# RWKV, cross-attention and quantised linear layer on eight cores: no dummy transposes at the start, output projection on unsplit fp32 operands, gate's exponential kept in PSUM, norms ahead of score maxima

## The chip, the cores and the metric

The kernel runs on the 8 cores of one Trainium2 chip. Each core works on one batch element alone; no core waits for another. The metric is the device time of the slowest core in microseconds. The profile shows one execution, on the slowest of its cores (core 2).

## What is computed

For a batch of 8 sequences of 512 tokens and 512 channels, three pre-norm residual layers:

```python
xs = shift(x);  xk, xv, xr = x*tm_m + xs*(1 - tm_m)          # after layernorm
K, V, R = xk @ Wk.T, xv @ Wv.T, xr @ Wr.T                    # fp32, 512 x 512
# per channel, over time (stabilised by running maxima):
#   y = (e1*aa + e2*v) / (e1*bb + e2);  aa, bb decay and take up exp(k)*v, exp(k)
x = x + (sigmoid(R) * y) @ Wo.T
# cross attention: 16 heads of 32 on 77 context tokens, then relu feed-forward
o = softmax(q @ keys.T / sqrt(32)) @ values
x = x + (relu(o @ W1 + b1) @ W2 + b2)
# int8 linear layer: rows quantised to int8, weight int8
x = x + (x_q @ wq.T) * x_scale * w_scale + bias              # after layernorm
```

## The kernel before

Each engine has its own instruction list, written by hand; waits between engines are semaphores. Nothing is reordered at build time, so the order of the code is the order in each engine's queue. Five queues take part: TensorE, VectorE, ScalarE, GpSimd and SyncE, which issues all DMAs.

The recurrence is cut into 8 units n: h = n // 4 is the half of 256 tokens, d = n % 4 the block of 128 channels. For a unit, TensorE's `project(n)` gives K, V and R with 4 fp32 matmuls each into PSUM (bank_s; two buffers by n % 2). A record of the trace is half an fp32 matmul: an fp32 matmul appears as two. VectorE then runs `maxima` (a scan of running maxima, tile pp), `key_gaps` (eb), and, in the loop's next turn, `recurrence` (two scans into sums, and den) and `quotient`, which multiplies den by 1 + exp(-R) and takes the reciprocal. ScalarE's `unit_steps` and `gate` do the exponentials and copies; GpSimd's `gaps`, `weigh_values`, `numerator` and `result` do the rest, up to rw, the gated result. VectorE's loop turn n issues maxima and key gaps of unit n + 1 and then recurrence and quotient of unit n.

The output projection `output(h)` multiplies rw with wo. Matmuls outside the projections work on operands split in two fp32r parts, hi (rounded by ScalarE) and lo (the rest), with three products: hi x hi, lo x hi, hi x lo. So rw_hi comes from ScalarE's `round_mixed`, rw_lo from VectorE's `split_mixed`, one loop turn after rw, and wo_hi and wo_lo from `round_weights` and `split_weights` at n = 2. output(0) stands between project(5) and project(6): first blocks 0 to 2 of both token tiles, then block 3 of both. output(1) stands after scores(0,0).

After unit 4, VectorE adds output(0) to x (`add_mixed`) with its statistics and normalises both tiles; TensorE transposes them, makes `queries(0)`, and `scores(h, s)` fill all four banks of bank_s. The softmax of a tile of 128 tokens is: `highest` (maxima over keys, and offset), ScalarE's `exponentials` for the first 8 heads, `shift` on VectorE and one more exponential for the other 8, `invert`, `first_probabilities`. Then `attend(0)` begins with transposes of the probabilities (L387). The rest of the kernel (attention, `hidden`, `mlp`, quantised layer) follows.

At the start TensorE does 18 transposes of the identity (`keep_clock`), transposes the normalised first half (`mix_transposes(0)`), does 4 more identity transposes, and then `context_keys`, which waits for the DMAs of ctxT, wk and bk (ctx_loaded). The second group of transposes, `mix_transposes(1)` (L281 into bank_r), stands within project(1).

## Time and profile before

| quantity | value |
|---|---|
| median of 3 runs | 185.23 us (184.82 to 186.09) |
| the profiled execution | 185.51 us |
| its span on the slowest core | 183.3 us (176.7 to 183.3 over the cores) |
| TensorE busy, share of span | 161.8 us, 88% |
| VectorE busy | 131.9 us, 72% |
| ScalarE busy | 93.0 us, 51% |
| GpSimd busy | 105.8 us, 58% |
| mean granted TensorE clock, cores | 0.957 to 0.980 |

The span is from the first to the last instruction of one core; the device time of the execution is 2.2 us longer. A busy share is an average over stages with different limits. The granted clock is 1.00 at 2.4 GHz and 0.50 at 1.2 GHz; where a row covers both, it is their mean. Durations of TensorE's records are latencies and overlap.

### The profile page before, as it was taken

The numbers are of one execution on the slowest core, as the hardware profiler recorded it, in microseconds if no ns is written. First come the engines' busy times: TensorE is split into PE (matmuls) and PEld (weight loads), VectorE is DVE, ScalarE is ACT, GpSimd is POOL, SyncE is SP. The second block draws the span as 40 slices with busy tenths as digits, with TensorE's granted clock in tenths as the row PEclk, the third lists the DMA queues.
The fourth block names the chain that finished last, engine by engine and source line by source line (L and its number), as shares of the span: only waits on it lengthen the run. The fifth ranks groups of instructions, "written<-read, shape, count | busy, mean of one in ns | idle before, by whom it ended". The sixth has DMA issues, their size and how long they took to land.

```text
span 183.3 us, 2797 instructions; the slowest of 8 cores (176.7 to 183.3 us)
## 1 busy us (share of the span) xinstructions
PE 161.8 (88%) x960; PEld 136.0 (74%) x960; DVE 131.9 (72%) x235; ACT 93.0 (51%) x242; POOL 105.8 (58%) x121
## 2 busy tenths in 40 slices
PE   6859999999946998898884999999999999999960
PEld 6659889888825687787542975999887589989550
DVE  2580189999999789999889985964666374009894
ACT  7243256297266108265194757969632748511510
POOL 1270677889367898486829996050831155323491
PEclk9999999999995799999999999999999999999998
DMA  4899989995000000002930020000000000000005
GB/s 118 173 300 262 260 206 274 222 290 223 4 0 0 0 0 0 0 0 76 383 116 0 0 63 2 0 4 0 0 0 0 4 0 0 4 0 0 0 19 210
DMA packets 13436, 14.71 MB, mean 80 GB/s; under 512 B 1776, under 2 KB 8688, under 8 KB 13424
## 3 DMA queue, kind: packets, MB, share of 16 engines
q1 hardware_dynamic: 13424, 14.56, 27.8%
q8 instruction: 7, 0.11, 0.3%
q14 instruction: 5, 0.04, 0.1%
HBM read 13.51 MB, written 1.05 MB: 79 GB/s over the span
## 4 chain that ended last, share of the span: by engine, by line
PE 47%; DVE 33%; issue 8%; DMA 4%; ACT 3%; SPq 2%; POOL 1%; DVEq 0%; POOLq 0%; ACTq 0%
PE bank_s L295 8%; PE bank_m L422 4%; DVE den L621 4%; PE bank_m L423 4%; PE bank_m L424 4%; DMA bk<-in_bk 4%; PE bank_r L462 4%; PE bank_r L461 4%; PE bank_r L460 4%; DVE den L618 3%; PE bank_r L303 3%; DVE sums L603 3%; DVE pp L583 3%; PE bank_s L396 2%; PE bank_s L387 2%
## 5 line engine op out<-in xcount | busy, mean ns | idle before, releaser
L295 PE MATMUL bank_s<-xm,w_mix 128*128 128x256 f32 x192 | 44.6, 393 | 0.0
L295 PEld LDWEIGHTS bank_s<-xm,w_mix 128*128 128x128 f32 x192 | 37.9, 199 | 5.4
L1175 POOL TENSOR_TENSOR h_lo<-ht,h_hi 128x512 fp32r<-128x512 f32 x8 | 10.6, 1329 | 18.5 <-ACT h_hi L999 18.3
L1086 POOL TENSOR_TENSOR rstd<-vareps,neghalf 128x1 f32<-128x1 f32 x12 | 8.0, 664 | 19.4 <-DVE vareps L542 19.4
L422 PE MATMUL bank_m<-oT_hi,w_hi 128*128 128x256 f32 x64 | 18.3, 285 | 0.0
L424 PE MATMUL bank_m<-oT_hi,w_lo 128*128 128x256 f32 x64 | 17.9, 280 | 0.0
L423 PE MATMUL bank_m<-oT_lo,w_hi 128*128 128x256 f32 x64 | 17.9, 280 | 0.0
L886 ACT ACTIVATE k<-bank_s 128x256 f32<-128x256 f32 x8 | 3.1, 384 | 29.0 <-DVE eb L589 29.0
L621 DVE RECIPROCAL den<-den 128x256 f32<-128x256 f32 x8 | 14.0, 1753 | 0.3
L958 ACT ACTIVATE prob<-bank_s,offset 128x77 f32<-128x77 f32 x32 | 9.9, 337 | 6.5 <-DVE offset L671 6.5
L422 PEld LDWEIGHTS bank_m<-oT_hi,w_hi 128*128 128x128 f32 x64 | 12.1, 189 | 0.8 <-issue 0.8
L423 PEld LDWEIGHTS bank_m<-oT_lo,w_hi 128*128 128x128 f32 x64 | 12.0, 188 | 0.0
L327 PE MATMUL bank_r<-wo_hi,rw_hi 128*128 128x512 f32 x16 | 7.7, 483 | 4.8 <-DVE rw_lo L632 4.8
L424 PEld LDWEIGHTS bank_m<-oT_hi,w_lo 128*128 128x128 f32 x64 | 12.0, 187 | 0.0
L462 PE MATMUL bank_r<-w_lo,h_hi 128*128 128x512 f32 (+1 forms) x32 | 11.7, 366 | 0.0
L461 PE MATMUL bank_r<-w_hi,h_lo 128*128 128x512 f32 (+1 forms) x32 | 11.7, 365 | 0.0
L460 PE MATMUL bank_r<-w_hi,h_hi 128*128 128x512 f32 (+1 forms) x32 | 11.7, 365 | 0.0
L709 DVE TENSOR_TENSOR x<-x,bank_r 128x512 f32<-128x512 f32 x3 | 2.1, 685 | 13.0 <-PE bank_r L462 13.0
L971 ACT ACTIVATE probT<-bank_s 77x512 f32<-77x512 f32 x12 | 6.7, 589 | 9.1 <-PE bank_s L387 9.1
L1161 POOL TENSOR_TENSOR w_lo<-w_raw,w_hi 128x512 fp32r<-128x512 f32 x8 | 10.5, 1346 | 0.0
L551 DVE BATCH_NORM_STATS2 stats<-x 128x6 f32<-128x512 f32 x11 | 7.6, 691 | 3.0 <-DMA x<-in_x 2.8
L583 DVE TENSOR_TENSOR_SCAN pp<-decay,bank_s 128x256 f32<-128x256 f32 x4 | 2.7, 684 | 9.7 <-PE bank_s L295 9.7
(173 smaller groups left out, 472.0 us busy)
## 6 DMA issues: line engine op xcount, KB each, us to landing
w_raw<-in_xW SPq DMA_DIRECT2D x2, 2048.0 KB, 15.8
x<-in_x SPq DMA_DIRECT2D x4, 256.0 KB, 4.7
w_mix<-in_WkT SPq DMA_DIRECT2D x4, 256.0 KB, 6.5
w_mix<-in_WvT SPq DMA_DIRECT2D x4, 256.0 KB, 6.8
w_mix<-in_WrT SPq DMA_DIRECT2D x4, 256.0 KB, 6.2
wo<-in_WoT SPq DMA_DIRECT2D x1, 1024.0 KB, 9.0
wq_raw<-in_xWq SPq DMA_DIRECT2D x1, 1024.0 KB, 11.9
wk<-in_xWk SPq DMA_DIRECT2D x1, 768.0 KB, 6.5
```

The costliest lines, as they stand in the source:

```text
L295: last = nc.tensor.matmul(bank_unit(m, n % 2), w_mix[:, m, c, d * P:(d + 1) * P], xm[:, h, m, c, :], start=(c == 0), stop=(c == NC - 1))
L422: nc.tensor.matmul(out, w1_hi[:, c, cols], oT_hi[:, c, :], start=(c == 0), stop=False)
L423: nc.tensor.matmul(out, w1_hi[:, c, cols], oT_lo[:, c, :], start=False, stop=False)
L424: last = nc.tensor.matmul(out, w1_lo[:, c, cols], oT_hi[:, c, :], start=False, stop=(c == NC - 1))
L460: nc.tensor.matmul(bank[:, cols], h_hi[:, e, r], w2_hi[:, e, cols], start=(e == 0), stop=False)
L461: nc.tensor.matmul(bank[:, cols], h_lo[:, e, r], w2_hi[:, e, cols], start=False, stop=False)
L462: last = nc.tensor.matmul(bank[:, cols], h_hi[:, e, r], w2_lo[:, e, cols], start=False, stop=(e == NF - 1))
L583: nc.vector.tensor_tensor_scan(pp[:, d, 1 + h * TT:1 + (h + 1) * TT], decay[:, d:d + 1].to_broadcast([P, TT]), bank_unit(K, q), first, ALU ...
L621: nc.vector.reciprocal(den[:], den[:]).then_inc(inv_ready, 1)
L958: last = nc.scalar.activation(prob[:, s, head], bank_s[:, c, col:col + M], ACT.Exp, scale=SCALE, bias=offset[:, s, head:head + 1], accum_o ...
L1161: nc.gpsimd.tensor_tensor(w1_lo[:, i, cols], w1_raw[:, i, cols], w1_hi[:, i, cols].bitcast(F32), ALU.subtract).then_inc(w1_ready, 1)
L1175: nc.gpsimd.tensor_tensor(h_lo[:, 2 * i:2 * i + 2, :], ht[:, i % H_SLOTS], h_hi[:, 2 * i:2 * i + 2, :].bitcast(F32), ALU.subtract).then_in ...
```

## The change

1. The 18 and 4 identity transposes at the start are gone (16 near the end stay). bk's DMA is issued ahead of ctxT and wk, and counts to the small tensors, for which ScalarE waits before its first exponential; `context_keys` waits for ctxT and wk only.
2. The output projection takes rw and wo as they are, in fp32: 8 matmuls of 512 columns per half in place of 24. All work that made rw_hi, rw_lo, wo_hi and wo_lo is gone from ScalarE and VectorE.
3. ScalarE writes exp(-R) back into R's PSUM bank instead of into an SBUF tile er; VectorE's gate multiply reads it there. So the next project into that bank, and scores(0,0), wait for gated_ready (the multiply) where they waited for R's copy. The last reciprocal goes to a PSUM bank too.
4. After the last unit, VectorE does both residual adds with statistics and both normalisations of tiles 2 and 3 ahead of the shift of tile 0 and the score maxima of tile 1. TensorE does the transposes of the second half and the last value product ahead of scores(0,1). ScalarE rounds all four parts of w1 ahead of the first exponentials. GpSimd's second half of w1_lo waits until the norms are done.

```diff
-START_ROUNDS, MIX_ROUNDS, END_ROUNDS = 18, 4, 16
+START_ROUNDS, MIX_ROUNDS, END_ROUNDS = 0, 0, 16
...
-            for dst, src in ((decay_log, "W"), (bonus, "U"), (tm, "tm")):
+            for dst, src in ((decay_log, "W"), (bonus, "U"), (tm, "tm"), (bk, "bk")):
                 sp.dma_start(dst[:], a[src]).then_inc(small_loaded, 16)
...
-            sp.dma_start(bk[:], a["bk"]).then_inc(ctx_loaded, 16)
...
                 for m in which:
-                    need(pe, copied[V if m == K else m], n - 1)
+                    need(pe, gated_ready if m == R else copied[V], n - 1)
...
-                            pe.wait_ge(rw_lo_ready, NC * h + d + 1)
-                            nc.tensor.matmul(bank_r[s][:], rw_hi[:, h, d, r], wo_hi[:, d, :], start=(d == 0), stop=False)
-                            nc.tensor.matmul(bank_r[s][:], rw_lo[:, h, d, r], wo_hi[:, d, :], start=False, stop=False)
-                            last = nc.tensor.matmul(bank_r[s][:], rw_hi[:, h, d, r], wo_lo[:, d, :], start=False,
+                            pe.wait_ge(rw_ready, NC * h + d + 1)
+                            last = nc.tensor.matmul(bank_r[s][:], rw[:, h, d, r], wo[:, d, :], start=(d == 0),
                                                     stop=(d == NC - 1))
...
-                    for m in (K, V, R):
-                        pe.wait_ge(copied[m], UNITS)
+                    pe.wait_ge(copied[V], UNITS)
+                    pe.wait_ge(gated_ready, UNITS)
...
             context_values(range(ND - 1))
-            scores(0, 1)
             transposes(1)
             context_values(range(ND - 1, ND))
+            scores(0, 1)
             queries(1)
...
-                nc.vector.scalar_tensor_tensor(out=den[:], in0=er[:, q], scalar=1.0, in1=den[:], op0=ALU.add, op1=ALU.mult
+                nc.vector.scalar_tensor_tensor(out=den[:], in0=bank_unit(R, q), scalar=1.0, in1=den[:], op0=ALU.add, op1=ALU.mult
                                                ).then_inc(gated_ready, 1)
...
-                if n == UNITS - 1:
-                    split_mixed(n - 1)
                 quotient(n)
-                if 0 < n < UNITS - 1:
-                    split_mixed(n - 1)
...
-                if n == 2:
-                    split_weights(wo, wo_hi, wo_lo, wo_hi_ready, 0, wo_ready, range(NC))
             last_result()
-            split_mixed(UNITS - 1)
             highest(0, 0)
-            add_mixed(SUB)
-            shift(0, 0)
-            statistics(1, SUB)
-            add_mixed(LAST)
-            statistics(1, LAST)
+            for g in range(SUB, NS):
+                add_mixed(g)
+                statistics(1, g)
             for g in range(SUB, NS):
                 normalize(1, g)
+            shift(0, 0)
+            split_x(1)
             highest(0, 1)
-            split_x(1)
             shift(0, 1)
...
-                need(act, gated_ready, n - 1)
-                nc.scalar.activation(er[:, q], bank_unit(R, q), ACT.Exp, scale=-1.0).then_inc(copied[R], 1)
+                nc.scalar.activation(bank_unit(R, q), bank_unit(R, q), ACT.Exp, scale=-1.0).then_inc(copied[R], 1)
```

VectorE's queue from the last unit's recurrence on, as it stood before (pp to x are the tiles named above; rw_lo is the low part of the gated result, prob the softmax tile, mv and vareps the norm's statistics):

```order
L603 SCALAR_TENSOR_TENSOR sums<-bank_m,sums,eb 128x256
L606 SCALAR_TENSOR_TENSOR sums<-bank_m,sums,kv 128x256
L611 TENSOR_TENSOR den<-e,sums 128x256
L632 TENSOR_TENSOR rw_lo<-rw,rw_hi 128x256
L618 SCALAR_TENSOR_TENSOR den<-er,den 128x256
L621 RECIPROCAL den<-den 128x256
L627 TENSOR_TENSOR rw<-num,den 128x256
L632 TENSOR_TENSOR rw_lo<-rw,rw_hi 128x256
L667 TENSOR_REDUCE smax<-bank_s 128x16
L671 TENSOR_SCALAR offset<-smax 128x16
L642 TENSOR_TENSOR x<-x,bank_r 128x512
L680 TENSOR_TENSOR prob<-bank_s,smax 128x308 x2
```

The same place of VectorE's queue after the change:

```order
L596 SCALAR_TENSOR_TENSOR sums<-bank_m,sums,eb 128x256
L599 SCALAR_TENSOR_TENSOR sums<-bank_m,sums,kv 128x256
L604 TENSOR_TENSOR den<-e,sums 128x256
L614 SCALAR_TENSOR_TENSOR den<-bank_s,den 128x256
L617 RECIPROCAL bank_m<-den 128x256
L623 TENSOR_TENSOR rw<-num,bank_m 128x256
L658 TENSOR_REDUCE smax<-bank_s 128x16
L662 TENSOR_SCALAR offset<-smax 128x16
L633 TENSOR_TENSOR x<-x,bank_r 128x512
```

Both rw_lo rows are gone, the gate multiply reads bank_s in place of er, and nothing but the two residual adds with their statistics and norms follows until the shift of tile 0 (prob<-bank_s,smax), which stood right behind the first add.

TensorE's queue around the second transposes, before (the rows ahead are output(1); bank_s<-keys are scores(0,1)):

```order
L329 MATMUL bank_r<-wo_lo,rw_hi 128x512
L312 MATMUL bank_r<-wv,ctxT 77x512 x2
L374 MATMUL bank_s<-keys_hi,q_hi 128x308
L375 MATMUL bank_s<-keys_hi,q_lo 128x308
L376 MATMUL bank_s<-keys_lo,q_hi 128x308
```

TensorE's queue at that place after the change:

```order
L322 MATMUL bank_r<-wo,rw 128x512 [waits rw_ready,q_lo_ready]
L322 MATMUL bank_r<-wo,rw 128x512 [waits rw_ready] x7
L307 MATMUL bank_r<-wv,ctxT 77x512 [waits x1_ready,wv_loaded]
L307 MATMUL bank_r<-wv,ctxT 77x512
L335 MATMUL bank_m<-ident,xn 128x128 [waits rw_ready,xn_ready]
L335 MATMUL bank_m<-ident,xn 128x128 x7
L307 MATMUL bank_r<-wv,ctxT 77x512
L367 MATMUL bank_s<-keys_hi,q_hi 128x308 [waits first_exp_ready,s_read]
```

The transposes of the normalised second half (bank_m<-ident,xn) and the third value product now stand ahead of the scores of tile 1, and the output projection is 8 matmuls instead of 24.

## Rows read from the trace of the kernel before

**Rows 1.** Busy time by stretch: stretch, length, engines' busy time (records), clock, DMA share, GB/s.

```profile
27.42:50.50 23.08, 23.08 (x112) 20.44 (x111) 22.55 (x36) 14.00 (x35) 17.51 (x24) 1.00 0.72 202
50.50:63.37 12.87, 8.65 (x26) 5.92 (x26) 11.60 (x18) 6.71 (x18) 9.60 (x13) 0.73 0.00 0
83.13:84.89 1.76, 1.76 (x12) 1.76 (x13) 1.76 (x5) 1.76 (x3) 0.75 (x1) 1.00 0.00 0
106.64:183.30 76.66, 69.75 (x518) 58.64 (x516) 45.14 (x84) 38.98 (x98) 32.97 (x27) 0.99 0.05 18
```

The engines of these rows are, in order, TensorE's matmuls, its weight loads, VectorE, ScalarE, GpSimd.

**Rows 2.** Timeline of TensorE at the start, core 2: start, us, engine, line, operation.

```profile
11.28 5.40 PE L303 MATMUL bank_r<-ctxT,wk 128*128 128x77 f32 x24 [1.87 <-DMA bk<-in_bk]
16.48 11.11 PE L295 MATMUL bank_s<-xm,w_mix 128*128 128x256 f32 x40
27.42 1.04 PE L281 MATMUL bank_r<-ident,xn 128*128 128x128 f32 x8
```

**Rows 3.** The same timeline on core 6.

```profile
9.58 2.90 PE L303 MATMUL bank_r<-ctxT,wk 128*128 128x77 f32 x24 [1.50 <-DMA bk<-in_bk]
12.32 8.84 PE L295 MATMUL bank_s<-xm,w_mix 128*128 128x256 f32 x40
21.00 1.04 PE L281 MATMUL bank_r<-ident,xn 128*128 128x128 f32 x8
```

**Rows 4.** wk's DMA: issue and page's landing time on core 2; landing on core 7.

```profile
3.54 0.49 SPq L232 DMA_DIRECT2D wk<-in_xWk x1
...
wk<-in_xWk SPq DMA_DIRECT2D x1, 768.0 KB, 6.5
...
DMA to landing us min/median/max: 6.8/6.8/6.8
```

**Rows 5.** Single lines of VectorE: ns min/median/max, first and last start, forms.

```profile
L618 DVE SCALAR_TENSOR_TENSOR den<-er,den x8: 418/838/849, 30.3 to 84.6; 128x256 f32<-128x256 f32 x8
...
L658 DVE SCALAR_TENSOR_TENSOR q_lo<-bank_r,bq,q_hi x4: 472/474/474, 81.1 to 82.2; 128x256 fp32r<-128x256 f32 x4
...
L632 DVE TENSOR_TENSOR rw_lo<-rw,rw_hi x8: 359/361/950, 39.7 to 88.8; 128x256 fp32r<-128x256 f32 x8
...
L638 DVE TENSOR_TENSOR wo_lo<-wo,wo_hi x4: 678/679/1208, 47.7 to 50.0; 128x512 fp32r<-128x512 f32 x4
```

**Rows 6.** Timeline: the first two value products.

```profile
92.10 1.91 PE L312 MATMUL bank_r<-wv,ctxT 128*77 128x512 f32 x4 [0.58 <-DVE x L642]
```

**Rows 7.** Timeline around output(0), TensorE, VectorE and GpSimd.

```profile
56.42 0.80 PE L327 MATMUL bank_r<-wo_hi,rw_hi 128*128 128x512 f32 x1 [4.04 <-DVE rw_lo L632]
...
62.58 4.97 POOL L1142 TENSOR_TENSOR wq_lo<-wq_raw,wq_hi 128x512 fp32r<-128x512 f32 x4
...
63.10 0.69 DVE L642 TENSOR_TENSOR x<-x,bank_r 128x512 f32<-128x512 f32 x1 [1.07 <-PE bank_r L329]
...
64.84 0.68 DVE L642 TENSOR_TENSOR x<-x,bank_r 128x512 f32<-128x512 f32 x1
...
67.25 0.75 DVE L583 TENSOR_TENSOR_SCAN pp<-decay,pp,bank_s 128x256 f32<-128x256 f32 x1 [0.60 <-PE bank_s L295]
```

**Rows 8.** Timeline: the last reciprocal.

```profile
85.02 1.75 DVE L621 RECIPROCAL den<-den 128x256 f32<-128x256 f32 x1
```

**Rows 9.** Timeline from the residual add of tile 2 to the softmax sum of tile 1.

```profile
91.27 0.68 DVE L642 TENSOR_TENSOR x<-x,bank_r 128x512 f32<-128x512 f32 x1
...
96.36 1.48 DVE L558 TENSOR_SCALAR xn<-x,mv,rstd 128x512 f32<-128x512 f32 x1 [0.44 <-POOL rstd L1086]
...
97.75 1.43 DVE L667 TENSOR_REDUCE smax<-bank_s 128x16 f32<-128x1232 f32 x1
...
100.25 0.33 ACT L958 ACTIVATE prob<-bank_s,offset 128x77 f32<-128x77 f32 x1 [0.52 <-DVE offset L671]
...
102.67 0.76 ACT L962 ACTIVATE prob<-prob 128x616 f32<-128x616 f32 x1
...
103.92 0.79 DVE L688 TENSOR_REDUCE ssum<-prob 128x8 f32<-128x616 f32 x1
```

More of the change, by code:

```diff
@@ L94, in decoder @@
         x = sb("x", [P, NS, C])
-        (wo,), (wo_lo,) = overlay(nc, ctx, [("wo", [P, NC, C], F32)], [("wo_lo", [P, NC, C], F32R)])
+        wo = sb("wo", [P, NC, C])
         wq_hi = sb("wq_hi", [P, NC, C], F32R)
-        (w1_hi,), (wo_hi, pp) = overlay(nc, ctx, [("w1_hi", [P, NC, FF], F32R)],
-                                        [("wo_hi", [P, NC, C], F32R), ("pp", [P, NC, T + 1], F32)])
+        (pp,), (w1_hi,) = overlay(nc, ctx, [("pp", [P, NC, T + 1], F32)], [("w1_hi", [P, NC, FF], F32R)])
         (wq_raw, w1_raw), (wq_lo, w1_lo) = overlay(
@@ L129, in decoder @@
         unit = [P, 2, TT]
-        (w2_hi, qscale, qbias), (k, v, er, eb, e2, sums, num, den) = overlay(
+        (w2_hi, qscale, qbias), (k, v, eb, e2, sums, num, den) = overlay(
             nc, ctx, [("w2_hi", [P, NF, C], F32R), ("qscale", [P, C], F32), ("qbias", [P, C], F32)],
-            [("k", unit, F32), ("v", unit, F32), ("er", unit, F32), ("eb", unit, F32),
+            [("k", unit, F32), ("v", unit, F32), ("eb", unit, F32),
              ("e2", unit, F32), ("sums", [P, NC, 2, T + 1], F32),
@@ L137, in decoder @@
             [("ctxT", [P, ND, M], F32), ("wk", [P, ND, C], F32), ("wv", [P, ND, C], F32), ("bv", [P, C], F32)])
-        (h_lo,), (rw_lo,), (rw,) = overlay(nc, ctx, [("h_lo", [P, NF, TT], F32R)], [("rw_lo", [P, HALVES, NC, TT], F32R)],
-                                           [("rw", [P, HALVES, NC, TT], F32)])
+        (h_lo,), (rw,) = overlay(nc, ctx, [("h_lo", [P, NF, TT], F32R)], [("rw", [P, HALVES, NC, TT], F32)])
         bank_s = ctx.enter_context(nc.psum_tensor("bank_s", [P, 4, 512], F32))
@@ L317, in output @@
                 if h == 0:
-                    pe.wait_ge(wo_ready, NC)
+                    pe.wait_ge(wo_loaded, 16)
                 else:
@@ L336, in transposes @@
                 if h:
-                    pe.wait_ge(aa_ready, UNITS)
+                    pe.wait_ge(rw_ready, UNITS)
                 for i in range(2):
@@ L611, in recurrence, with inverse @@
                 nc.vector.tensor_tensor(den[:], e2[:, q], bb[:, h * TT:(h + 1) * TT], ALU.add).then_inc(den_ready, 1)
+            def inverse(n):
+                return bank_decay(n % 2) if n == UNITS - 1 else den[:]
             def quotient(n):
@@ L617, in quotient @@
                 dve.wait_ge(copied[R], n + 1)
-                nc.vector.scalar_tensor_tensor(out=den[:], in0=er[:, q], scalar=1.0, in1=den[:], op0=ALU.add, op1=ALU.mult
+                nc.vector.scalar_tensor_tensor(out=den[:], in0=bank_unit(R, q), scalar=1.0, in1=den[:], op0=ALU.add, op1=ALU.mult
                                                ).then_inc(gated_ready, 1)
                 dve.wait_ge(gated_ready, n + 1)
-                nc.vector.reciprocal(den[:], den[:]).then_inc(inv_ready, 1)
+                nc.vector.reciprocal(inverse(n), den[:]).then_inc(inv_ready, 1)
             def last_result():
@@ L626, in last_result @@
                 dve.wait_ge(num_ready, UNITS)
-                nc.vector.tensor_tensor(rw[:, HALVES - 1, NC - 1, :], num[:], den[:], ALU.mult).then_inc(rw_ready, 1)
-            def split_mixed(n):
-                h, d = n // NC, n % NC
-                dve.wait_ge(rw_hi_ready, n + 1)
-                nc.vector.tensor_tensor(rw_lo[:, h, d, :], rw[:, h, d, :], rw_hi[:, h, d, :].bitcast(F32), ALU.subtract
-                                        ).then_inc(rw_lo_ready, 1)
+                nc.vector.tensor_tensor(rw[:, HALVES - 1, NC - 1, :], num[:], inverse(UNITS - 1), ALU.mult
+                                        ).then_inc(rw_ready, 1)
             def split_weights(raw, hi, lo, hi_ready, before, ready, parts):
@@ L1036, in _ @@
                     weigh_difference(1)
-                    round_weights(wo, wo_hi, wo_loaded, range(NC), wo_hi_ready)
                 if n == UNITS - 1:
@@ L1220, in _ @@
                 deviations(1, g)
+            pool.wait_ge(xn_ready, 2 * NS)
             split_hidden_weights(range(2, 4))
```

26 lines of the change are left out of this document (5 added, 21 removed).

## The prediction

> **What bounds the kernel now.** The first view to read is busy time by stretch [rows 1]. From 27.4 to 50.5 us TensorE is busy for 23.08 of 23.08 us and VectorE for 22.55: both are full. From 50.5 to 63.4 TensorE is busy for only 8.65 us of 12.87, its clock at a mean of 0.73, while VectorE stays near full. From 106.6 to the end TensorE is busy for 69.75 of 76.66 us. So the attention and feed-forward half hangs on TensorE, the recurrence on VectorE, with TensorE close behind.
>
> The second view is TensorE's timeline of the start, on several cores. On core 2, the slowest, the key projection starts when bk has landed, at 11.28, and takes 5.20 us to the next row; the 40 records of the first projections take 10.94 [rows 2]. On core 6 the same two take 2.74 and 8.68 [rows 3]. That is the difference between the two clock levels: core 2 ran at 1.2 GHz until about 16.48 + 2 x (10.94 - 8.68) = 21.0 us, although it had done the 18 transposes too (the granted clock is read as 1.00 there, so the durations decide). All eight spans end 155.7 to 156.1 us after the second group of transposes starts: on core 2, 183.3 - 27.42 = 155.9; on core 6, 176.7 - 21.00 = 155.7. The start thus counts one for one, and the slowest start sets the time.
>
> **Part 1, the start.** The 22 removed transposes lie in TensorE's idle time. On core 2 they bought no clock, so there their removal costs nothing; on cores like core 6 it costs up to (5.20 - 2.74) + (10.94 - 8.68) = 4.7 us, and core 6 is 6.6 us ahead of core 2. bk moves ahead of wk. On core 2 wk was issued at 3.54 and landed 6.5 us later, at 10.0, 1.2 us ahead of bk; on core 7 it landed at 3.5 + 6.8 = 10.3 [rows 4]. One more small issue ahead costs between 0 and the 0.5 us of an issue slot. With every core cold, the slowest has 10.3 + 0.1 to 0.6, + 5.2 + 10.9 = 26.5 to 27.0 against 27.42: 0.4 to 0.9 gained, and up to 2 if the clock rises early. I take 0.7.
> **Part 2, VectorE until the sixth unit.** Three things leave its queue. The gate's multiply took 838 ns at the median, and 418 in its one short case; the form with one operand in PSUM takes 474 [rows 5] and follows at 0.41, so each unit saves 0.43, five times by 62 us: 2.2. rw_lo, 361 ns, goes too: four times by then, 0.3 each in step: 1.2. wo_lo, 4 x 0.68 with its gaps, is 3.0 [rows 5]. The sum is 6.4, plus the 0.7 of the start.
> The Trainium skill's page "SBUF — State Buffer" (SBUF: two separate sides) has it that a VectorE instruction with two SBUF inputs and a reading GpSimd one lock each other out; the trace agrees, 838 against 418. The Trainium skill's page "Perfetto Trace Analysis" (Optimizing Scalar/DVE Operations) gives VectorE about 60 ns of access on SBUF and 125 on PSUM; by that alone the move would lose 8 x 65 ns, an estimate of 0.5 us, where the rows gain 3.
>
> What is late next is TensorE. Its projections up to unit 5 end at 50.5 - 0.7 = 49.8. The wait of R for the gate's multiply (gated_ready instead of R's copy) bites at unit 4, where that multiply would end some 0.4 after TensorE arrives: 50.1. Then the output projection. No row shows an fp32 matmul with a moving side of 512 on 128 output rows; the nearest, 4 records (2 matmuls) of 128x512 [rows 6], takes 1.91 with 0.59 of it the last record's own latency, so 0.44 a record. Eight matmuls are 16 records: 7.0 us, against 24 x 0.23 = 5.6 for the split form. From below 0.427 a record (twice the 0.2135 of 104 records in 22.2 us [rows 1]) gives 6.8; from above 0.48 gives 7.7. The old wait of 4.04 us for rw_lo [rows 7] goes, as rw needs only the reciprocal and GpSimd's product. So it ends at 57.1, K and V of unit 6 at + 8 x 0.43 = 60.6, and maxima(6) starts at 60.7 where it started at 67.25 [rows 7]: 6.5 gained. The two residual adds with statistics, 1.74 each [rows 7], start at 56.3 and end at 59.8, within TensorE's time. GpSimd's wq_lo, 4.97 us [rows 7], ends near 60.6 and its two rstd near 61.7, just as the normalising asks for them; if they are late, up to 0.5 is lost.
>
> **Part 3, to the last reciprocal.** It ended at 85.02 + 1.75 = 86.77 [rows 8], 19.5 after maxima(6). Off go two gate multiplies' savings (0.9; the eighth was short already) and three rw_lo (1.0). The queries' second half then arrives later than VectorE does: + 0.6. So 60.7 + 19.5 - 1.9 + 0.6 = 78.9; call it T. T is 7.9 earlier.
>
> **Part 4, what takes it back.** scores(0,0) waits now for the gate's last multiply, since R stands in its bank: it starts at T - 1.75, where it started at 83.13, 3.6 ahead of the old T, and takes 1.76 [rows 1]: done at T. output(1) is 7.0 us: halves full at T + 6.2 and T + 7.1. The old one had 18 of 24 records done by then. So add_mixed(2), at 91.27 before [rows 9], starts at T + 6.3 = 85.2, VectorE idle some 4 us ahead of it. Two adds with statistics at 1.74 end at T + 9.8; rstd and one normalisation 1.4 together (an estimate: the last one took 1.48 with GpSimd's w_lo beside it [rows 9], which now waits for xn_ready): T + 11.2. Transposes 0.9 (1.04 with the last one's latency [rows 2]), the last value product 0.9, scores(0,1) 1.8: T + 14.8 = 93.7. The scores of the second tile, before done while VectorE still normalised, are now behind all that. From there a chain of one after the other: smax 1.43, offset 0.2, eight exponentials and a long one from 100.25 to 103.43, 3.2, then sum, reciprocal, multiply 1.9 (103.92 to the 105.8 ahead of attention) [rows 9]: 6.7 with handovers 6.9, T + 21.7 = 100.6. TensorE's queries (5.8 us) end a little before that, at T + 20.7. Attention starts at 100.7 instead of 106.64 [rows 1]: 5.9 gained. ScalarE's four w1 roundings now stand in one go ahead of the first exponentials (before two and two); the wait of VectorE for output(1) covers them, and half a microsecond too long there would cost nothing, since the first tile's exponentials are wanted only at T + 11. From attention on no instruction changes, so the gain is carried to the end; w2's DMA is issued seven us earlier and has time.
> For contention (the offset stood 1.07 between smax and exponentials once, not 0.2) and for short falls of the clock I take off 0.7. The sum is 5.2.
>
> The profiled execution took 185.51 us, 2.2 more than its span; 185.51 - 5.2 = 180.3. It lies 0.3 over the median of 185.23.
>
> **The rivals.** (A) VectorE remains the only bound and TensorE's longer fp32 matmuls hide: then all the VectorE work taken off counts, 7 x 0.43 + 8 x 0.32 + 3.0 [rows 5] and the start's 0.7: 9.3, less the 0.6 for the queries: 8.7, so 176.8. For it speaks that VectorE is the busier in [rows 1]; against it that TensorE was full beside it up to 50.5. 12%.
> (B) The clock falls in the new pauses. By the sums above I find TensorE idle for about 2.5 us ahead of scores(0,0), 2.4 ahead of the second transposes and 1 ahead of attention. After the old pause of 4.04 the clock stood at half for 12.87 x 0.27 / 0.5 = 6.9 us [rows 1, 7]; there VectorE's lateness covered it. Now TensorE-bound work stands right behind the pauses. A fall of that length costs half of it, 3.5 us. One gives 183.8: 10%. Two, 187.3, slower than before; the point from which it turns is 10.4 us at half clock more in all: 5%.
> (C) The start costs: with no early work the clock rises later than at about 21 us on the slowest core. Each us later costs 0.5; 4 us give 182.3. Core 2 rose without help from the transposes, so 8%.
> (D) The reordering gives nothing back because the softmax chain is longer still, or wo's precision path is the same length as the old one: 183.5 to 185, within 1%. 5%.
> The forecast itself has 60%, from 178.2 to 182.3.
>
> **How the numbers follow.** A change within 1% (1.85 us) is about what a measurement of this kernel cannot tell from none. Over 1% faster means below 183.4: the forecast, A, C and a part of B: 0.84. Within: the rest of B's single fall and D, 0.11. Slower by over 1%: 0.05. The range takes in A and B's single fall, and leaves out the double one and the tails: 176.5 to 184.0.
>
> **What would show it.** The key projection of every core takes over 5 us and the first 40 records near 10; the second transposes of the slowest core start at 26 to 27. The gate's multiply stands near 0.45 in all eight units. output(0) runs without a pause for 7 us and the clock dip near 55 is gone. maxima(6) near 60.7, last reciprocal ending near 79, VectorE idle for 4 us ahead of add_mixed(2), attention near 100.7. I am wrong if fp32 records of 512 take other than 0.43 to 0.48, if the clock falls between 75 and 95, or if another core's start decides.

## The result: 0.5% faster, and how the profile after reads

The changed kernel takes 184.38 us (median of 20 runs, 183.99 to 185.04), the kernel before 185.24 in the same measurement: a ratio of 0.9954 (95% interval 0.9939 to 0.9970). The forecast was 180.3 us, 5 less; 0.9 was gained. The profiled execution took 184.57 us, its slowest core (core 6) has a span of 182.6; the others have 181.1 to 182.1, and core 7 177.6. In some executions of every kernel the cores of one die run some per cent longer at a lower clock: ratios here and below leave these out and medians keep them, except that of the gate alone, whose median is over the three of eleven executions without them, and of the output projection alone, which has one such execution in eight and whose trace is read on the other die.

TensorE's timeline of core 6 in the changed kernel (start, us, engine, line, operation, count, in brackets the idle time ahead and who ended it), which answers to [rows 2, 7]:

```profile
11.46 5.40 PE L298 MATMUL bank_r<-ctxT,wk 128*128 128x77 f32 x24 [3.13 <-DMA wk<-in_xWk]
16.65 10.74 PE L290 MATMUL bank_s<-xm,w_mix 128*128 128x256 f32 x40
27.23 1.04 PE L276 MATMUL bank_r<-ident,xn 128*128 128x128 f32 x8
...
50.90 7.03 PE L322 MATMUL bank_r<-wo,rw 128*128 128x512 f32 x16
...
78.06 0.38 PE L367 MATMUL bank_s<-keys_hi,q_hi 128*128 128x308 f32 x1 [2.28 <-DVE den L614]
...
80.89 7.55 PE L322 MATMUL bank_r<-wo,rw 128*128 128x512 f32 x16
...
92.67 1.09 PE L335 MATMUL bank_m<-ident,xn 128*128 128x128 f32 x8 [2.30 <-DVE xn L551]
...
94.06 0.70 PE L367 MATMUL bank_s<-keys_hi,q_hi 128*128 128x308 f32 x1
...
105.17 1.40 PE L380 MATMUL bank_s<-ident,prob 128*77 128x128 f32 x8 [3.25 <-DVE prob L687]
...
113.68 0.38 PE L415 MATMUL bank_m<-oT_hi,w_hi 128*128 128x256 f32 x1
```

Behind the start, three pauses of more than 2 us stand in front of work that all the rest hangs on: 2.28 ahead of scores(0,0), 2.30 ahead of transposes(1), the transposes of the normalised second half, and 3.25 ahead of attention. Busy time by stretch of the same core (stretch, length, TensorE busy, clock, DMA share, GB/s) shows what two of them set off:

```profile
52.00:56.00 4.00, 4.00 (x10) 1.00 0.02 4
78.00:82.00 4.00, 3.94 (x14) 0.57 0.79 274
104.00:108.00 4.00, 2.83 (x20) 0.73 0.20 61
108.00:112.00 4.00, 4.00 (x38) 0.84 0.04 10
```

The half clock of before at 50 to 63 us [rows 1] is gone; instead the clock is at 1.2 GHz from 78.5 to 81.9 and again from 105.8 to 109.2, 3.4 us each. The expectation of the third experiment below reads them from wider stretches, as 78.2 to 81.5 and 105.1 to 109.9. Where it falls differs between the cores of this execution: cores 0 to 3 and 6 have these two falls, cores 4 and 5 the first and one at 92 to 93, behind the pause ahead of transposes(1), and core 7 only one at 89, at the same place.

VectorE's timeline of that core, which answers to [rows 7 to 9]:

```profile
57.10 0.69 DVE L633 TENSOR_TENSOR x<-x,bank_r 128x512 f32<-128x512 f32 x1 [1.68 <-PE bank_r L322]
...
61.42 0.75 DVE L576 TENSOR_TENSOR_SCAN pp<-decay,pp,bank_s 128x256 f32<-128x256 f32 x1 [0.76 <-PE bank_s L290]
...
77.49 0.42 DVE L614 SCALAR_TENSOR_TENSOR den<-bank_s,den 128x256 f32<-128x256 f32 x1
77.95 1.76 DVE L617 RECIPROCAL bank_m<-den 128x256 f32<-128x256 f32 x1
...
87.62 0.69 DVE L633 TENSOR_TENSOR x<-x,bank_r 128x512 f32<-128x512 f32 x1 [4.61 <-PE bank_r L322]
...
96.36 1.44 DVE L658 TENSOR_REDUCE smax<-bank_s 128x16 f32<-128x1232 f32 x1 [0.41 <-PE bank_s L369]
97.84 2.13 DVE L662 TENSOR_SCALAR offset<-smax 128x16 f32<-128x16 f32 x1
...
104.32 0.80 DVE L687 TENSOR_TENSOR prob<-prob,sinv 128x616 f32<-128x616 f32 x1
```

maxima(6) starts at 61.42 and not at 67.25, the last reciprocal ends at 79.71 and not at 86.77: 7.1 us ahead. Attention starts only 1.5 us ahead, at 105.17 against 106.64. So 5.6 us are lost between the two; the forecast had 2.0 of them in its own sum (7.9 ahead at the last reciprocal, 5.9 at attention). The last line to see is the offset, an operation on 16 columns: 2.13 us. GpSimd at that time, in its own timeline:

```profile
92.70 5.03 POOL L1127 TENSOR_TENSOR w_lo<-w_raw,w_hi 128x512 fp32r<-128x512 f32 x4 [0.66 <-DVE xn L551]
97.65 1.82 POOL L1189 MEMSET probT<- 128x2048 f32 x1
99.40 0.54 POOL L1191 MEMSET vals<- 128x512 f32 x1
```

The offset ends at 99.97, GpSimd's two memsets at 99.94.

From the first hidden projection on, every core of every kernel here needs 69.0 us (68.9 to 69.7), so three marks tell all: T2, the start of the second group of transposes, mix_transposes(1), at 27.42 in [rows 2]; the start of scores(0,0); and the first hidden projection. In the table the core is the slowest of the profiled execution, or one near it (of the output projection alone, the slowest of the other die); "T2 to scores" holds the recurrence, "scores to hidden" Part 4 of the forecast and attention.

| kernel | core | T2 to scores | scores to hidden | sum | median us | ratio to before |
|---|---|---|---|---|---|---|
| before | 2 | 55.7 | 31.0 | 86.7 | 185.2 | 1 |
| changed | 6 | 50.8 | 35.6 | 86.5 | 184.38 | 0.9954 |
| forecast | | 50.4 | 31.1 | 81.5 | 180.3 | |
| start restored | 0 | 50.8 | 35.6 | 86.3 | 184.80 | 0.9948 |
| start only, on before | 1 | 55.7 | 32.4 | 88.1 | 185.63 | 1.001 |
| gate only, on before | 0 | 56.0 | 32.8 | 88.8 | 186.98 | 1.0077 |
| output only, on before | 7 | 51.8 | 30.9 | 82.6 | 180.8 (one) | |
| gate back in SBUF | 6 | 51.8 | 32.8 | 84.5 | 183.09 | 0.9865 |
| order undone | 7 | 50.8 | 34.7 | 85.5 | 183.79 | 0.9878 |
| memsets early | 4 | 50.8 | 34.1 | 84.9 | 182.54 | 0.9813 |
| clock kept | 1 | 50.8 | 33.2 | 84.0 | 182.57 | 0.9826 |
| last gate unit in SBUF | 3 | 49.1 | 34.1 | 83.1 | 181.17 | 0.9769 |
| memsets and clock | 4 | 50.8 | 31.5 | 82.3 | 180.83 | 0.9739 |
| order undone, clock kept | 7 | 50.8 | 30.9 | 81.7 | 179.93 | 0.9703 |

### The profile page after: what moved, and what is told of

The parts are those of the page before. It is cut to its first block, busy times and chain, and to the rows that moved or that the text cites. A ratio compares the mean times of both kernels' runs of the same rounds, so it can differ in the third digit from the quotient of the medians.

```text
span 182.6 us, 2690 instructions; the slowest of 8 cores (177.6 to 182.6 us)
## 1 busy us (share of the span) xinstructions
PE 158.0 (87%) x922; PEld 128.9 (71%) x922; DVE 120.1 (66%) x223; ACT 88.9 (49%) x230; POOL 103.8 (57%) x121
## 4 chain that ended last, share of the span: by engine, by line
PE 65%; DVE 17%; issue 5%; ACT 5%; DMA 4%; SPq 2%; POOL 1%; DVEq 0%; POOLq 0%; ACTq 0%
PE bank_s L290 13%; PE bank_r L322 7%; PE bank_m L415 4%; PE bank_m L416 4%; PE bank_m L417 4%; DMA wk<-in_xWk 4%; PE bank_r L455 4%; PE bank_r L454 4%; PE bank_r L453 4%; PE bank_s L380 3%; PE bank_r L298 3%; PE bank_s L389 2%; PE bank_s L367 2%; PE bank_s L369 1%; DVE pp L576 1%
## 5 line engine op out<-in xcount | busy, mean ns | idle before, releaser
L322 PE MATMUL bank_r<-wo,rw 128*128 128x512 f32 x32 | 14.6, 610 | 0.0
L617 DVE RECIPROCAL den<-den 128x256 f32<-128x256 f32 x7 | 12.3, 1753 | 0.2
L322 PEld LDWEIGHTS bank_r<-wo,rw 128*128 128x128 f32 x32 | 6.4, 202 | 7.0 <-issue 6.7
L1127 POOL TENSOR_TENSOR w_lo<-w_raw,w_hi 128x512 fp32r<-128x512 f32 x8 | 10.0, 1281 | 0.7 <-DVE xn L551 0.7
L380 PE MATMUL bank_s<-ident,prob 128*77 128x128 f32 x48 | 7.2, 298 | 3.3 <-DVE prob L687 3.3
```

The lines of the kernel that those rows point to most:

```text
L322: last = nc.tensor.matmul(bank_r[s][:], rw[:, h, d, r], wo[:, d, :], start=(d == 0), stop=(d == NC - 1))
L380: last = nc.tensor.transpose(bank_pt[i % len(bank_pt)][0:M, j * TT + s * P:j * TT + (s + 1) * P], prob[:, s, 2 * i + j, :], ident[:])
L617: nc.vector.reciprocal(inverse(n), den[:]).then_inc(inv_ready, 1)
L1127: nc.gpsimd.tensor_tensor(w1_lo[:, i, cols], w1_raw[:, i, cols], w1_hi[:, i, cols].bitcast(F32), ALU.subtract).then_inc(w1_ready, 1)
```

## The experiments on the three losses

**The reordering undone.**

```diff
@@ TensorE
             context_values(range(ND - 1))
+            scores(0, 1)
             transposes(1)
             context_values(range(ND - 1, ND))
-            scores(0, 1)
@@ VectorE, behind highest(0, 0)
-            for g in range(SUB, NS):
-                add_mixed(g)
-                statistics(1, g)
+            add_mixed(SUB)
+            shift(0, 0)
+            statistics(1, SUB)
+            add_mixed(LAST)
+            statistics(1, LAST)
...
```

> The changed kernel with only its reordering of the second half undone: scores(0,1) stands again ahead of transposes(1) on TensorE, highest(0,1) behind the norms with the shift ahead of the statistics on VectorE, the w1 rounding of ScalarE is split in two again and GpSimd has no wait for the norms. If the reordering is what gives the gain back (forecast order of events: scores(0,1) behind the norms is late), this is faster than the changed kernel, 182 to 183 us. If the reordering is worth something and the loss is in the clock and in the held offset instead, this is slower than the changed kernel by 1 to 2 us, 185.5 to 186.5 us.

Measured 183.79 us, 0.9878 (0.9839 to 0.9917). In the same measurement the changed kernel with the start restored took 184.80, so undoing the order gains 1.0 us. The first theory on record there holds in sign and the second falls: the new order is worth nothing in the kernel as changed. On core 7 the clock fell at 78.5 for 3.4 us and again at 95.6, behind the pause ahead of transposes(1), for 6.8; on core 0 it never fell, and there scores to hidden took 30.85 us, the forecast's length with the old order.

**The memsets moved.**

```diff
@@ GpSimd
             split_hidden_weights(range(2))
+            pool.wait_ge(full[R], UNITS)
+            nc.gpsimd.memset(probT[:], 0.0).then_inc(pt_zeroed, 1)
+            pool.wait_ge(aa_ready, UNITS)
+            nc.gpsimd.memset(vals[:], 0.0).then_inc(vals_zeroed, 1)
             for g in range(SUB, NS):
                 deviations(1, g)
...
```

> The changed kernel with GpSimd's two memsets (of probT and vals) moved ahead of the second norms' deviations, into the time in which it waits for them. Theory 1, that a memset holds VectorE's 128x16 offset (2.13 us at 97.84 in the changed kernel): the offset takes 0.2 to 0.5 us, attention starts 1.6 to 2 us earlier, at 103.2 to 103.6, and the time is 182.4 to 182.9 us. Rival, that the offset is slow by itself or something else ends last there: the offset stays at 1 us or more and the time is within 0.5 us of the changed kernel's 184.4.

Measured 182.54 us, 0.9813 (0.9772 to 0.9854), inside theory 1's range. VectorE's and GpSimd's timelines of core 4 show the cost moving with the memsets: the offset of the second tile takes 0.18, and that of the first, now beside them, 2.94, ending at 84.84 where the memset of vals ends at 84.82. There VectorE would have idled for output(1), so it costs nothing.

```profile
81.90 2.94 DVE L662 TENSOR_SCALAR offset<-smax 128x16 f32<-128x16 f32 x1
```

```profile
82.55 1.80 POOL L1186 MEMSET probT<- 128x2048 f32 x1
84.29 0.53 POOL L1188 MEMSET vals<- 128x512 f32 x1
```

A second gain came with it: TensorE's pause ahead of attention shrank to 1.3 us on this core, and the clock held (attention to hidden 7.3 us, against 8.5 on core 6 of the changed kernel). The time is in the range, but partly by this gain, which the theory did not have: on core 4, the slowest, attention started at 104.47 and not at 103.2 to 103.6, since the clock fell at 92 there. Set beside cores of the changed kernel with the same fall ahead of transposes(1), the memsets' new place brings little: scores to hidden 34.1 against 34.4 on its cores 4 and 5. Where the clock fell only behind scores(0,0), on cores 0, 5, 6 and 7 here, scores to hidden is 32.3 to 32.4, against 35.6: the held offset and the fall at attention are gone together.

**The clock kept.**

```diff
@@ TensorE
+            pe.wait_ge(aa_ready, UNITS - 1)
+            keep_clock(16, bank_m[0])
             scores(0, 0)
...
             queries(1)
+            pe.wait_ge(x1_ready, NS)
+            keep_clock(20, bank_r[1])
             attend(0)
```

> The changed kernel with transposes of the identity in the two pauses of TensorE ahead of which its clock falls: 16 ahead of scores(0,0), once seven of the eight gate units are done, and 20 ahead of the first attention, once the second group's x1 is there. Theory 2, that the clock falls because of these pauses (0.50 of full speed from 78.2 to 81.5 and from 105.1 to 109.9): scores(0,0) takes 1.8 us instead of 2.8, attention to the hidden projections 7.5 instead of 8.5, and the time is 182.0 to 183.0 us. Rival, that the clock falls for another reason or that the rounds only shift the fall: the granted clock in these stretches stays at 0.5 and the time stays at 184 to 184.8 us, or grows by what the rounds take.

Measured 182.57 us, 0.9826 (0.9798 to 0.9854). Busy time by stretch on core 1:

```profile
78.00:80.00 2.00, 2.00 (x13) 1.00 0.80 183
80.00:88.00 8.00, 7.99 (x19) 1.00 0.93 255
91.00:93.00 2.00, 2.00 (x9) 0.63 0.00 0
93.00:95.00 2.00, 2.00 (x7) 0.52 0.00 0
106.00:111.00 5.00, 4.77 (x48) 1.00 0.07 16
```

Both filled pauses keep 2.4 GHz behind them on every core; the third, unfilled, now has a fall on seven of the eight. A fall there makes transposes(1) to the end of scores(0,1) take 5.3 us instead of 3.7, but scores(0,1) then ends late enough that the offset meets the last of the memsets only (0.42 us). So theory 2 holds and each pause over 2 us is a place where the clock may go; behind scores(0,0) it went on cores 0 to 6 of the changed kernel and not on core 7.

**Both, and the third pause filled** (18 more transposes ahead of transposes(1)).

> The changed kernel with both remedies and one place more: GpSimd's memsets ahead of the second norms, and transposes of the identity in all three pauses of TensorE, 16 ahead of scores(0,0), 18 ahead of transposes(1), 20 ahead of the first attention. If the two losses (the clock in the new pauses and the held offset) are all of the forecast gain that is missing, the stretch from the start of scores(0,0) to the first hidden projection is 30.9 us on every core (forecast 31.1, the changed kernel 35.6 on core 6), and the time is 179.8 to 180.8 us. Rival, that a third thing is late: that stretch stays above 32 us, 181.5 us or more.

Measured 180.83 us, 0.9739 (0.9697 to 0.9781), the upper edge of the range. The clock is 1.00 in every stretch from 76 to 110 us, scores to hidden takes 31.5 us on all cores, against 31.1 in the forecast. The held offset and the clock behind the pauses are the missing gain, to 0.5 us.

**The old order with the clock kept** (rounds of 16 and 18 in its two pauses).

> The changed kernel with its reordering of the second half undone (scores(0,1) ahead of transposes(1), highest(0,1) behind the norms) and transposes of the identity in the pauses of the old order, 16 ahead of scores(0,0) and 18 ahead of transposes(1). Theory 4, that the reordering itself is worth nothing once the clock holds: from the start of scores(0,0) to the first hidden projection 30.9 us on every core, as on the one core of the undone order whose clock never fell (77.95 to 108.80), and 179.8 to 180.8 us, the same as its partner with the new order. Rival, that the new order is worth the 1 to 2 us that the old one loses in its held offset and norm: this one is 1 us or more slower than its partner.

Measured 179.93 us, 0.9703 (0.9666 to 0.9739). Theory 4 holds: with the clock kept the new order brings nothing; it is the slower by 0.9 us of median, 0.7 of it in scores to hidden, though its partner above had the early memsets too. The intervals of the two overlap (0.9697 to 0.9781 and 0.9666 to 0.9739), so that it is slower is shown only by the pair in the section on a faster version below.

## The experiments on the start and on Part 2

**The start rounds put back, and their removal alone on the kernel before** (both one line: `START_ROUNDS, MIX_ROUNDS = 18, 4` and `0, 0`).

> The changed kernel with the transposes of the identity at the start put back (18 rounds and 4 in each mix, as in the kernel before). Theory 3, that without them the first projections run at a cold clock on every core and lose what the earlier start gave: the first 40 projections take 5.4 to 9 us on some cores, second transposes start at 27.0 to 27.6 on the slowest, and the time stays within 0.4 us of 184.4. Rival, that the removal is what costs the gain: second transposes at 25 to 26 on every core and 182.5 to 183.3 us.

> The kernel before with only the transposes of the identity at the start removed (18 rounds and 4 in each mix become none). The prediction gave this part 0.7 us. After putting the rounds back in the changed kernel moved nothing, theory 3 is that this part is worth 0 on its own too: 184.9 to 185.9 us, a ratio to before of 0.997 to 1.002. Rival, as predicted: 184.5 us or less, a ratio below 0.996.

184.80 us, 0.9948 (0.9927 to 0.9968), and 185.63 us, 1.001 (0.9983 to 1.0036): the rounds are worth nothing in either kernel. bk's move was never tested by itself. In the changed kernel the key projection takes 5.40 us on all eight cores, in the kernel before 2.90 to 5.40. The removal makes the quick cores slow, and the slowest core is where it was: T2 at 27.65 on core 4 against 27.42 [rows 2]. wk set off the key projection at 11.46 on core 6, 1.4 us later than its landing at 10.0 on core 2 of before [rows 4], which ate the earlier bk; over the cores the key projection starts between 9.95 and 11.54.

**The gate's exponential in SBUF again.**

```diff
-                nc.vector.scalar_tensor_tensor(out=den[:], in0=bank_unit(R, q), scalar=1.0, in1=den[:], op0=ALU.add, op1=ALU.mult
+                nc.vector.scalar_tensor_tensor(out=den[:], in0=er[:, q], scalar=1.0, in1=den[:], op0=ALU.add, op1=ALU.mult
-                nc.scalar.activation(bank_unit(R, q), bank_unit(R, q), ACT.Exp, scale=-1.0)
+                nc.scalar.activation(er[:, q], bank_unit(R, q), ACT.Exp, scale=-1.0)
-                    need(pe, gated_ready if m == R else copied[V], n - 1)
+                    need(pe, copied[R] if m == R else copied[V], n - 1)
```

> The changed kernel with the gate's exponential written to its own SBUF tile again, so that VectorE's gate multiply has two SBUF inputs as before. If the prediction's step on VectorE is right in size, each of the eight gate multiplies costs 0.84 instead of 0.42 us and scores(0,0) starts 2.5 to 3.4 us later (80.6 to 81.5), 187 to 188 us. Rival, that VectorE is not what sets that stretch any more, since the output projection is shorter: within 1 us of the changed kernel, 184 to 185.5 us.

183.09 us, 0.9865 (0.9825 to 0.9906): faster than the changed kernel by 0.9%, which neither theory had. VectorE's multiply takes 0.85 again and TensorE's timeline on core 6 has:

```profile
65.16 1.50 PE L335 MATMUL bank_r<-ident,xn 128*128 128x128 f32 x8 [2.04 <-DVE xn L551]
...
79.34 0.38 PE L367 MATMUL bank_s<-keys_hi,q_hi 128*128 128x308 f32 x1 [0.56 <-ACT er L888]
```

scores(0,0) starts 0.9 us later after T2 (51.8 against 50.8), not 3.1; and it waits for ScalarE for 0.56 and no longer for VectorE for 2.28. These 0.9 us are the clock's as well: VectorE is late with the norm of the first half, TensorE pauses 2.04 us ahead of its transposes (0.55 in the changed kernel), and the clock falls there for 3.4 us on cores 0, 5 and 6. On the five cores where it holds, scores(0,0) starts 50.6 to 50.7 after T2, no later than in the changed kernel. With the pause ahead of scores(0,0) gone the clock stays up behind it, so that taking this part out gains more than it costs.

**Only the last unit's exponential in SBUF.**

```diff
+                gate_exp = er[:] if n == UNITS - 1 else bank_unit(R, q)
-                nc.scalar.activation(bank_unit(R, q), bank_unit(R, q), ACT.Exp, scale=-1.0)
+                nc.scalar.activation(gate_exp, bank_unit(R, q), ACT.Exp, scale=-1.0)
...
-                    pe.wait_ge(gated_ready, UNITS)
+                    pe.wait_ge(copied[R], UNITS)
```

> The changed kernel with one activation and one multiply changed: the exponential of the last of the eight gate units goes to a tile in SBUF, so that scores(0,0) waits for ScalarE to have left the PSUM bank (76.2) and no longer for VectorE's last gate multiply (77.9). Theory 5, that the pause of 2.28 us ahead of scores(0,0) is made by the gate's exponential in PSUM, whose bank VectorE holds, and that the clock falls because of it: the pause is gone, scores(0,0) follows the last projection within 0.6 us, 48.9 to 49.5 us after the second transposes instead of 50.8, the clock stays at 1.00 through scores(0,0) and output(1), which ends at about 85.1 to 86 instead of 88.4, and the time is 181.3 to 182.7 us. Rival, that VectorE is behind whatever the bank does: output(1) waits for the last rw at 80.2 before most of its matmuls, ends at 86.7 or later, and the time is 183 us or more.

181.17 us, 0.9769 (0.9747 to 0.9791), 3.2 us under the changed kernel for one tile of one unit, and just below theory 5's range. TensorE's and VectorE's timelines of core 3:

```profile
76.23 0.38 PE L367 MATMUL bank_s<-keys_hi,q_hi 128*128 128x308 f32 x1 [0.57 <-ACT er L889]
...
78.01 7.03 PE L322 MATMUL bank_r<-wo,rw 128*128 128x512 f32 x16
```

```profile
77.38 0.84 DVE L615 SCALAR_TENSOR_TENSOR den<-er,den 128x256 f32<-128x256 f32 x1
...
84.22 0.69 DVE L634 TENSOR_TENSOR x<-x,bank_r 128x512 f32<-128x512 f32 x1 [1.15 <-PE bank_r L322]
```

What the seven units left in PSUM give can be read against the run before, which has all eight in SBUF: scores(0,0) starts 49.1 after T2 against 50.6, or 51.8 where the clock fell, and the time is 1.9 us less. output(1) ends 3.3 us sooner after T2 than in the changed kernel: 1.7 from the wait, 1.1 from scores(0,0) at full clock, 0.5 from its own matmuls. VectorE's idle time there falls from 4.61 to 1.15 us.

**Each half of Part 2 alone on the kernel before.** The first has only the unsplit output projection, bk's earlier load and the last reciprocal in PSUM, the second only the exponential in the bank with its waits.

> The kernel before with only the output projection on unsplit fp32 operands (no halves of wo and rw, their splits gone from VectorE), and bk's load ahead of wk's. Gate in SBUF, order, start rounds as before. Theory A, that this part bought nearly all of the earlier scores(0,0) (83.13 before, 78.06 in the changed kernel): scores(0,0) starts 51.5 to 52 us after the second transposes (before 55.7, changed kernel 50.8), and the time is 181 to 182.5 us. Rival, that the gate's part carried 3 us of it: 54 us after the second transposes and 183.5 to 184.5 us.

> The kernel before with only the gate's exponential left in its PSUM bank, TensorE's next R projection and scores(0,0) waiting for VectorE's gate multiply. Theory A: VectorE's eight multiplies go from 0.84 to 0.42 us, but the bank is held by VectorE, so TensorE pauses ahead of scores(0,0) and its clock falls there. VectorE was the bound up to scores(0,0) in the kernel before, so that starts up to 3 us earlier and then loses the pause and 1 us of clock: 183 to 185 us. Rival, as forecast (0.43 us a unit and nothing lost): 182 us or less.

Output alone: 180.8 us in the one execution that counts, below the 181 to 182.5 of theory A. Scores to hidden is 30.9 on cores 5 to 7, the forecast's length with the old order and the gate in SBUF. scores(0,0) starts 50.6 us after T2 on cores 5 and 6 and 51.7 to 51.8 on cores 4 and 7, where the clock fell at the same pause of 2.0 us ahead of the first half's transposes. Gate alone: 186.98 us, 1.0077 (1.0043 to 1.0112), slower by 1.4 us, where 183 to 185 was expected. TensorE's timeline of core 0 there has it waiting for VectorE's multiply 3.02 us ahead of scores(0,0) and its busy time by stretch shows half clock behind that:

```profile
83.56 0.59 PE L374 MATMUL bank_s<-keys_hi,q_hi 128*128 128x308 f32 x1 [3.02 <-DVE den L618]
```

```profile
82.00:84.00 2.00, 0.44 (x2) 0.67 0.29 39
84.00:86.00 2.00, 2.00 (x9) 0.50 0.87 322
86.00:88.00 2.00, 2.00 (x7) 0.50 0.97 373
88.00:90.00 2.00, 2.00 (x7) 0.62 1.00 320
```

VectorE's first offset is 2.8 us earlier after T2 than before (61.0 against 63.8), and none of it reaches TensorE, whose scores(0,0) starts 0.3 later.

## A version that beats both

VectorE has work it could do while it idles for output(1): in the new order and the old, `shift(0, 0)` stood behind the adds. The first of these kernels is the old order with the clock kept (16 rounds in each of its two pauses), this move, early memsets and the late second w1 split; the next two add the last unit in SBUF instead of the rounds ahead of scores(0,0), with either order; the last moves the memsets away from VectorE's offsets.

```diff
@@ VectorE
             highest(0, 0)
+            shift(0, 0)
             for g in range(SUB, NS):
                 add_mixed(g)
                 statistics(1, g)
             for g in range(SUB, NS):
                 normalize(1, g)
-            shift(0, 0)
...
@@ GpSimd, in numerator(n), behind the wait for present_ready (last kernel only)
+                if n == UNITS - 1:
+                    pool.wait_ge(full[R], UNITS)
+                    nc.gpsimd.memset(probT[:], 0.0).then_inc(pt_zeroed, 1)
```

> The undone order with clock rounds, which took 179.93 us, with VectorE's shift(0,0) moved into its idle time behind highest(0,0) (4.25 us there, 0.86 us of work), highest(0,1) still behind the norms, and GpSimd's second weight split behind the norms and its memsets ahead of the deviations. If VectorE is the bound from the end of output(1) to the attention in this order (it is busy without a gap from 85.9 to 102.4 on core 0 of the undone order), attention starts 1.5 to 2.2 us earlier: 0.86 for the shift and 0.9 for a norm held 1.48 instead of 0.55 us, a further 0.8 for the offset, until TensorE's queries(1) are the bound. Then 178.2 to 178.9 us. Rival, that TensorE's order of scores(0,1), transposes(1) and queries(1) is the bound: within 0.5 us of 179.9.

> Everything together on the undone order: the last gate unit's exponential in SBUF (no pause and no rounds ahead of scores(0,0)), 18 rounds ahead of transposes(1), shift(0,0) in VectorE's idle time, memsets early, GpSimd's second split behind the norms. If the pause at scores(0,0) is cut and the clock holds, output(1) ends 1.6 us earlier than in the undone order with clock rounds; with the early shift and the free norm and offset another 1 to 2: 176.5 to 178 us. Rival, that the clock falls without the rounds ahead of scores(0,0), or that VectorE's last reciprocal holds output(1): 178.5 to 180 us.

> Everything together on the changed kernel's order (scores(0,1) behind the second norms and their transposes): last gate unit's exponential in SBUF, memsets early, shift(0,0) early, 18 rounds ahead of transposes(1) and 20 ahead of the first attention. Scores(0,1) end 1.6 us earlier than in the partner with this order and both remedies, which took 180.83 us; VectorE's early shift is off the path here, since the chain behind scores(0,1) is ScalarE's. 179.0 to 179.5 us, slower than its partner with the old order by 1 to 2 us. Rival, that the orders are worth the same: within 0.5 us of each other.

> The best variant so far (178.32 us) with GpSimd's memset of probT in its 1.9 us wait ahead of the last numerator's sum, and that of vals ahead of its first weight split, so that neither stands beside VectorE's first offset, which took 3.40 us there and ended 0.02 us after the memset of vals, while shift and the first add were late with it. Theory 1: the first offset then ends with a step of the weight split, 1.3 us or less, the first add is not held (0.69 instead of 1.06 us), 177.6 to 178.1 us. Rival, that the last numerator, later by the memset, holds the last rw and output(1): 178.5 us or more.

178.48 us (0.9635, 0.9607 to 0.9663): scores to hidden is 29.5, as expected if VectorE bounds it. 178.32 (0.9617, 0.9596 to 0.9639): only 0.2 better, and not the 176.5 to 178 expected; T2 to scores fell to 49.1, but the first offset stood beside the memsets for 3.40 us and held the shift and the first add. 179.53 with the new order (0.9692, 0.9673 to 0.9712), 1.2 slower than its partner, as expected. And 176.72 us (0.9531, 0.9508 to 0.9553), better than expected. VectorE's and GpSimd's timelines of its core 5:

```profile
77.18 0.43 DVE L616 SCALAR_TENSOR_TENSOR den<-er,den 128x256 f32<-128x256 f32 x1
...
81.24 1.13 DVE L664 TENSOR_SCALAR offset<-smax 128x16 f32<-128x16 f32 x1
...
84.02 0.69 DVE L635 TENSOR_TENSOR x<-x,bank_r 128x512 f32<-128x512 f32 x1 [0.87 <-PE bank_r L322]
```

```profile
75.59 1.82 POOL L1103 MEMSET probT<- 128x2048 f32 x1 [0.56 <-PE bank_s L290]
...
78.64 4.94 POOL L1135 TENSOR_TENSOR w_lo<-w_raw,w_hi 128x512 fp32r<-128x512 f32 x4
```

The offset still waits for the third of four weight steps (78.64 + 3 x 1.235 = 82.35, the offset ends at 82.37), but ends 55.4 us after T2 where it ended 58.1 in the 178.32 us kernel. There TensorE waited ahead of scores(0,1), 0.44 us for the held add and 0.63 for the exponentials behind the offset; here it waits for neither, and attention starts 71.1 us after T2 instead of 72.5. That is nearly all of the 1.6 us. Beside the memset the last gate multiply, with both operands in SBUF, takes 0.43 instead of 0.84 us; that this adds to the gain is not shown.

## Why the prediction was wrong

**Part 1 missed, by 0.7.** The start was given 0.7 us, all of it by bk's move, and brings 0: the slowest core has T2 at 27.65 against 27.42. wk's landing varied by more than bk's place in the queue was priced at, and the forecast itself had noted that the slowest core was already cold.

**Part 2 and 3 were right in time, and wrong in what caused it.** output(0) took 7.03 us (7.0 forecast, 0.44 a record), the gate's multiply 0.42 in all units, maxima(6) came at 61.4 (60.7) and the last reciprocal ended at 79.7 (78.9); 0.5 of these differences are the start's, as T2 on core 6 is 27.23 and not 26.7. But the two halves were added up as if VectorE's time were the currency. Output alone gives 50.6 us from T2 to scores(0,0) where the clock holds, both give 50.8: in the changed kernel the gate's part moves scores(0,0) only on those cores where it spares them a fall of the clock, by 0.9. The time that it frees on VectorE is real, 1.5 us by the last-unit run (49.1), and the wait for the last unit's bank gives it back.

**Part 4 is the step that failed.** Its term for contention and clock was 0.7 us, though it named both things, the offset that had once stood 1.07 and the pauses; on core 6 they took 4.7. Against attention forecast at 100.7, it started at 105.2: 0.8 us that the last reciprocal was already late, 0.5 of them from the start, 1.6 from the clock falling behind the pause ahead of scores(0,0) (2.83 instead of 1.77 us for the scores, 7.55 instead of 7.03 for output(1)), 1.9 from the offset, forecast 0.2 and measured 2.13. That is 4.3 of 4.5. After it attention to hidden took 8.5 us because of the second fall, where the forecast carried over the 7.5 of before and kernels of this order whose clock holds there take 7.3: another 1.2. So 1.6, 1.9 and 1.2 are the 4.7. The pause was in the working ("TensorE idle for about 2.5 us ahead of scores(0,0)"), and was counted as free since scores(0,0) itself only moved by it; the last-unit run shows that removing it gives 3.2 us (184.38 to 181.17).

**Rival B was the right mechanism with a wrong size and chance.** Two falls came, in places named there, but they cost 1.6 and 1.2 us and not 3.5 each: they lasted 3.4 us each and not 6.9, and two falls had 5% (one had 10%). By rival B's price two falls would have made the kernel slower than before, which it is not. Rival D (the reordering gives nothing) came true in its outcome, with 5%: with the clock kept in both, the two orders differ by 0.9 us of median, and by 1.2 in the pair of the section above, the new one being the slower. That the 4.04 us wait for rw_lo would go, which the forecast had, was the gain, and output alone holds all of it, as far as one execution can tell.

What stays open: 0.2 of the 4.5 us; what bk's move is worth by itself; why the same pause loses the clock on one core and not on another; and the exact time of the output projection alone, which rests on one execution.

## What to carry to other kernels

When operands are moved to PSUM to relieve one engine, ask who reads the bank last: here the last unit's bank passed from ScalarE to VectorE, and the wait for it, with the fall of the clock behind it, cost 3.2 us, more than the 1.9 that the cheaper multiplies of the other seven units gave. A pause of 2 us on TensorE ahead of critical work has to be priced with what follows it at half clock, or filled. And before a reorder, look at what another engine does beside each tiny instruction on the path.

## What the runs showed of the hardware

- A 128x16 VectorE tensor_scalar from SBUF to SBUF takes 0.17 or 0.18 us alone and 0.4 to 3.4 beside GpSimd, and ends 0.02 to 0.03 us after a GpSimd instruction does: behind both memsets (99.97 against 99.94; 84.84 against 84.82), or at a step of the weight split. The 128x512 norm of the same form took 1.48 instead of 0.55 in the old order, beside GpSimd's weight split [rows 9]. The maxima, which read PSUM, took 1.43 or 1.44 throughout. The Trainium skill's page "SBUF — State Buffer" (Who interferes with whom) says that `tensor_scalar` can enter a mode that takes both port pairs and then contends with any GpSimd instruction, while a two-input one contends only with GpSimd's reads; the traces agree with both, the second by the last gate multiply's 0.43 us beside a memset and 0.84 beside GpSimd's sum (the last-unit run).
- Transposes of the identity hold the clock: 16 in 1.91 us ahead of scores(0,0) left it at 1.00 on all eight cores, where the empty pause of 2.28 us dropped it to 0.50 on seven.
- fp32 records of 512 columns follow each other by 0.43 us at 2.4 GHz (16 in 7.03 us, of which the last one's latency is 0.59).
- The same pause does not always lose the clock: of eight cores of the changed kernel, seven fell between 77.0 and 79.3 us, and core 7, whose scores(0,0) started 0.6 to 2.5 us ahead of the others', only at 89. Each of these falls lasted 3.4 us. Pauses of 2.0 us ahead of the first half's transposes, with the gate back in SBUF, lost it on three cores of eight.
